# Rotated rows staged in a buffer of two pairs, three pairs ahead, and split into the ring of heads afterwards

### What does this kernel compute?

```python
h = _layernorm(x) * (1 + ca) + sa
c_q = _rmsnorm(h @ Wq_down, q_norm_w)                  # 48 latents
q = (c_q @ Wq_up);   q_rope = _apply_rope(h @ Wq_rope)  # 16 heads, 64 rotary columns each
c_kv = _rmsnorm(h @ Wkv_down, kv_norm_w)               # 64 latents
k = (c_kv @ Wk_up);  v = (c_kv @ Wv_up);  k_rope = _apply_rope(h @ Wk_rope)
scores = (q . k + q_rope . k_rope) * scale             # 512 x 512 for each batch and head
attn = softmax(scores);  out = (attn . v) @ Wout
x = x + ga * out
...                                                    # then the experts
```

### What was edited?

`fill` moves the rotated sums, unsplit, from `turns` (and the key latents from `kl_f`) into `rows_f`, which holds two pairs, with ten transfers of half the former size in place of twelve; it no longer waits for the ring. It runs three pairs ahead (`LEAD = 3`) in place of two. The query latents, already split, go into the ring by one transfer a head, four for each batch (`fill_latents`); the slots keep them for the batch. ScalarE's `high_rows` and VectorE's `low_rows` form the parts of one side of one head, at units 1 and 2 of each four, straight into the ring; `score_max` waits for the high parts and `score` for the low ones. A `turn` is placed one unit later in VectorE's order, a `rotate` one unit later in GpSimd's, and the first stage prepares three pairs in place of two.

```diff
-FILLS = 12
+FILLS = 10
+LEAD = 3
...
-        at[8 * p].append(("pr", 0, p + 2))
-        at[8 * p + 1].append(("pr", 1, p + 2))
-        at[8 * p + 2].append(("kl", p + 2))
+        at[8 * p].append(("pr", 0, p + LEAD))
+        at[8 * p + 1].append(("pr", 1, p + LEAD))
+        at[8 * p + 2].append(("kl", p + LEAD))
...
-        eo_hl = sb2("eo_hl", [P, 2, 2, SEQ], F32R)
-        kl_hl = sb2("kl_hl", [P, 2, SEQ], F32R)
+        rows_f = sb2("rows_f", [P, 2, 2, 2, SEQ])
+        kl_f = sb2("kl_f", [P, SEQ])
...
             def fill(i, r):
-                done, base = filled[r % 2], 2 * (r % 2)
...
-                    sp.wait_ge(s_score, UNITS * i + 8 * (r - 1))
...
+                done, z = filled[r % 2], r % 2
                 for w in range(2):
-                    sp.wait_ge(s_eol, 2 * pair_count(i, r) + w + 1)
+                    sp.wait_ge(s_eo, 2 * pair_count(i, r) + w + 1)
                     for x in range(2):
                         for h in range(2):
-                            sp.dma_start(qk_f[rows, base + h, x], eo_f[of, w]).then_inc(done, 16)
+                            sp.dma_start(rows_f[RD + 32 * w:RD + 32 * (w + 1), z, x, h],
+                                         turns[32 * (2 * x + h):32 * (2 * x + h + 1), 0, w]).then_inc(done, 16)
+                    if w == 0:
+                        sp.wait_ge(s_kl, pair_count(i, r) + 1)
+                        for h in range(2):
+                            sp.dma_start(rows_f[SPARE:RD, z, 1, h], kl_f[h * KL:h * KL + QL]).then_inc(done, 16)
+
+            def fill_latents(i, s):
...
+                    sp.wait_ge(s_score, UNITS * i + TB * (s - RING + 1))
+                sp.dma_start(qk[SPARE:RD, s % RING, 0].bitcast(F32).rearrange("p a t -> p (a t)").unsqueeze(1), latents)\
+                    .then_inc(q_lat[s % RING], 16)
...
             def score_max(i, k):
-                if q == 0 and s % 2 == 0:
-                    pe.wait_ge(filled[(s // 2) % 2], fills(i, s // 2))
+                if q == 0:
+                    pe.wait_ge(s_hi, 2 * (head_count(i, s) + 1))
...
             def score(i, w):
                 if c == 0:
+                    pe.wait_ge(s_lo, 2 * (head_count(i, s) + 1))
...
             def turn(i, k, t):
+                if w == 0 and (i is not None or r > 0):
+                    dve.wait_ge(filled[(r - 1) % 2], fills(i, r - 1))
...
+            def low_rows(i, s, x):
+                rows = of_rows(x)
+                dve.wait_ge(s_hi, 2 * head_count(i, s) + 2 - x)
+                dve.tensor_tensor(qk[rows, s % RING, x, 1, :], rows_f[rows, (s // 2) % 2, x, s % 2, :],
+                                  qk[rows, s % RING, x, 0, :].bitcast(F32), ALU.subtract).then_inc(s_lo, 1)
...
                     row_max(i, u + MAX_AHEAD)
-                    for t in AUX_AT[u]:
+                    if u % TB in (1, 2):
+                        low_rows(i, u // TB + LEAD, 2 - u % TB)
+                    for t in (AUX_AT[u - 1] if u > 0 else ()):
                         if t[0] == "pr":
                             turn(i, AUX_K[t], t)
...
-                    if u % 8 == 3:
-                        low_rotary(i, r, 0)
-                    if u % 8 == 4:
-                        low_rotary(i, r, 1)
-                        low_latents(i, AUX_K[("kl", r)], r)
...
+            def high_rows(i, s, x):
+                rows = of_rows(x)
+                if x:
+                    act.wait_ge(filled[(s // 2) % 2], fills(i, s // 2))
+                    if i is not None:
+                        act.wait_ge(s_score, UNITS * i + TB * (s - RING + 1) + 1)
+                act.activation(qk[rows, s % RING, x, 0, :], rows_f[rows, (s // 2) % 2, x, s % 2, :], ACT.Copy).then_inc(s_hi, 1)
...
                     exponentials(i, u + AHEAD)
-                    if u % 8 == 2:
-                        staging_free(i, r)
-                        high_rotary(i, r, 0)
+                    if u % TB in (1, 2):
+                        high_rows(i, u // TB + LEAD, 2 - u % TB)
                     if u % 8 == 3:
-                        high_rotary(i, r, 1)
-                        high_latents(i, AUX_K[("kl", r)], r)
+                        r = u // 8 + LEAD
+                        key_latents(i, AUX_K[("kl", r)], r)
...
                     low_probs(i, u + AHEAD)
-                    if u % 8 == 1:
-                        rotate(i, u // 8 + 2)
+                    if u % 8 == 2:
+                        rotate(i, u // 8 + LEAD)
```

More of the change, by code:

```diff
@@ L101, in aux_plan @@
     return at
-AUX_FIRST = [("pr", 0, 0), ("pr", 1, 0), ("kl", 0), ("pr", 0, 1), ("pr", 1, 1), ("kl", 1), ("sh", 0)]
+AUX_FIRST = [t for r in range(LEAD) for t in (("pr", 0, r), ("pr", 1, r), ("kl", r))] + [("sh", 0)]
 AUX_AT = aux_plan()
@@ L327, in program @@
         filled = [sem("filled0"), sem("filled1")]
+        q_lat = [sem(f"q_lat{j}") for j in range(RING)]
         s_score, s_max, s_exp, s_mm, s_sh, s_pv, s_norm, s_rinv = (sem(n) for n in
@@ L334, in program @@
         s_ol, m_h = sem("s_ol"), sem("m_h")
-        s_turn, s_eo, s_eoh, s_eol, s_klh, s_kll, s_ot, s_yg, s_x = (sem(n) for n in
-            ("s_turn", "s_eo", "s_eoh", "s_eol", "s_klh", "s_kll", "s_ot", "s_yg", "s_x"))
+        s_turn, s_eo, s_hi, s_lo, s_kl, s_ot, s_yg, s_x = (sem(n) for n in
+            ("s_turn", "s_eo", "s_hi", "s_lo", "s_kl", "s_ot", "s_yg", "s_x"))
         stored, mb_mm, mb_ev, ld_f = (sem(n) for n in
@@ L382, in read_out @@
             if t[0] == "kl":
-                return s_kll, pair_count(i, t[1]) + 1
+                return s_kl, pair_count(i, t[1]) + 1
             if t[0] == "ot":
@@ L398, in fills, with of_rows @@
             return 16 * FILLS * ((r // 2 if i is None else (PAIRS // 2) * i + r // 2) + 1)
+        def of_rows(x):
+            return slice(0, P) if x else slice(RD, P)
         def op_count(i, g, n):
@@ L510, in fill @@
             def fill(i, r):
-                done, base = filled[r % 2], 2 * (r % 2)
[L513 to L516, removed]
-                    sp.wait_ge(s_score, UNITS * i + 8 * (r - 1))
-                latents = lat_st[KL:LATENTS].bitcast(F32).rearrange("p z a t -> p z (a t)")[:, bass.ds(par, 1), :]
-                qk_f, eo_f, kl_f = qk[:].bitcast(F32), eo_hl[:].bitcast(F32), kl_hl[:].bitcast(F32)
@@ L527, in fill @@
                     for x in range(2):
                         for h in range(2):
-                            rows = slice(RD + 32 * w, RD + 32 * (w + 1))
-                            of = slice(32 * (2 * x + h), 32 * (2 * x + h + 1))
-                            sp.dma_start(qk_f[rows, base + h, x], eo_f[of, w]).then_inc(done, 16)
+                            sp.dma_start(rows_f[RD + 32 * w:RD + 32 * (w + 1), z, x, h],
+                                         turns[32 * (2 * x + h):32 * (2 * x + h + 1), 0, w]).then_inc(done, 16)
@@ new lines, in fill @@
+                    if w == 0:
[3 more added lines that the diff above has]
+            def fill_latents(i, s):
+                par = 0 if i is None else (i + 1) % 2
+                latents = lat_st[KL:LATENTS].bitcast(F32).rearrange("p z a t -> p z (a t)")[:, bass.ds(par, 1), :]
+                if i is None:
+                    sp.wait_ge(*((m_mm, 4) if s >= 2 else (wr_l, 1)))
+                else:
+                    sp.wait_ge(s_score, UNITS * i + TB * (s - RING + 1))
+                sp.dma_start(qk[SPARE:RD, s % RING, 0].bitcast(F32).rearrange("p a t -> p (a t)").unsqueeze(1), latents)\
+                    .then_inc(q_lat[s % RING], 16)
@@ L548, in _ @@
             store_modulations(2)
+            fill_latents(None, 0)
+            fill_latents(None, 1)
             fill(None, 0)
@@ L552, in _ @@
             fill(None, 1)
+            fill_latents(None, 2)
+            fill_latents(None, 3)
+            fill(None, 2)
             sp.wait_ge(p_st, 16 * (NB - 1))
@@ L559, in _ @@
             with sp.Fori(0, NB) as i:
-                sp.wait_ge(filled[0], fills(i, 0))
-                sp.wait_ge(filled[1], fills(i, 1))
+                for q in q_lat:
+                    sp.wait_ge(q, 16 * (i + 1))
                 sp.wait_ge(aux_done, aux_count(i, 0))
                 stage_latents((i + 1) % NB, (i + 1) % 2)
-                for r in range(2, PAIRS - 1):
+                for r in range(LEAD, PAIRS - 1):
                     fill(i, r)
@@ L567, in _ @@
                 stage_inputs((i + 1) % NB)
-                for r in range(PAIRS - 1, PAIRS + 2):
-                    fill(i, r)
+                fill(i, PAIRS - 1)
+                fill(i, PAIRS)
+                sp.wait_ge(staged_l, 16 * (i + 1))
+                fill_latents(i, H)
+                fill(i, PAIRS + 1)
+                fill_latents(i, H + 1)
+                fill_latents(i, H + 2)
+                fill(i, PAIRS + 2)
+                fill_latents(i, H + 3)
                 sp.dma_start(slots[bass.ds(i * (PADS * P), PADS * P)].rearrange("(s p) n -> p s n", p=P),
@@ L574, in _ @@
```

(87 more changed lines are left out.)

### What does the profiler show before the change?

How to read it: one execution, slowest core, us unless ns; L and a number is a source line. 1 busy time by engine, 2 the same in 40 slices (tenths; PEclk the granted TensorE clock), 3 DMA queues, 4 the chain that set the end, 5 groups by cost and what they waited for, 6 DMA issues and landing times.

```text
span 1334.7 us, 23838 instructions
## 1 busy us (share of the span) xinstructions
PE 994.3 (74%) x7315; PEld 793.7 (59%) x7316; DVE 744.9 (56%) x1632; ACT 564.1 (42%) x1068; POOL 670.1 (50%) x675
## 2 busy tenths in 40 slices
PE   4668687687778867877876877778355969999960
PEld 4555565565555645655655656556344958999950
DVE  5666455455445644554554455456847745666647
ACT  1215456445444544554464455445112423444420
POOL 4416455545545644654555455456405773555544
PEclk9788898888888988888989889889656988999985
DMA  5654323426432445243344524333862223333335
GB/s 186 241 150 110 73 56 83 116 56 171 91 67 56 110 88 149 70 99 68 70 97 95 155 56 93 75 87 75 255 198 72 106 107 111 117 117 117 116 113 230
DMA packets 64142, 150.25 MB, mean 113 GB/s; under 512 B 12399, under 2 KB 37366, under 8 KB 62030
## 3 DMA queue, kind: packets, MB, share of 16 engines
q1 hardware_dynamic: 57126, 131.09, 37.1%
q0 software_dynamic: 6912, 17.84, 3.8%
HBM read 47.43 MB, written 41.16 MB: 66 GB/s over the span
## 4 chain that ended last, share of the span: by engine, by line
PE 45%; SPq 14%; DVE 14%; DMA 10%; issue 10%; POOL 6%; ACT 1%; DVEq 0%; POOLq 0%; ACTq 0%
SPq L531 11%; PE bank L633 9%; PE bank L634 8%; DMA qk<-eo_hl 8%; PE bank L635 8%; PE bank L1015 5%; POOL slots L1809 5%; PE bank L765 4%; DVE eo_hl L1185 3%; PE bank L789 3%; SPq L524 3%; PE bank L736 2%; DVE kl_hl L1190 2%; DVE nmax L1209 1%; PE bank L987 1%
## 5 line engine op out<-in xcount | busy, mean ns | idle before, releaser
L1764 POOL TENSOR_TENSOR p_lo<-p_f,p_hi 128x512 f16<-128x512 f32 x259 | 313.8, 1216 | 358.2 <-ACT p_f L1572 357.5
L1209 DVE TENSOR_REDUCE nmax<-bank 128x1 f32<-128x512 f32 x264 | 180.6, 685 | 228.6 <-PE bank L765 225.2
L1567 ACT ACTIVATE p_hi<-bank,log_up 128x512 f16<-128x512 f32 x259 | 177.1, 684 | 199.7 <-PE bank L635 195.6
L765 PE MATMUL bank<-qk 128*128 128x512 f32 x264 | 135.7, 517 | 150.0 <-DMA qk<-eo_hl 148.6
L1572 ACT ACTIVATE p_f<-bank,log_up 128x512 f32<-128x512 f32 x259 | 175.6, 678 | 0.0
L789 PEld LDWEIGHTS bank<-vals,p_hi 128*128 128x128 f16 x2048 | 110.5, 98 | 78.4 <-issue 55.2
L789 PE MATMUL bank<-vals,p_hi 128*128 x2048 | 139.8, 195 | 17.2 <-POOL p_lo L1764 17.1
L765 PEld LDWEIGHTS bank<-qk 128*128 128x128 f32 x264 | 53.6, 204 | 157.1 <-issue 153.0
L1180 DVE TENSOR_TENSOR turns<-bank,trig_s 128x512 f32<-128x512 f32 x68 | 47.0, 691 | 148.3 <-PE bank L635 148.2
L1547 ACT ACTIVATE qk<-bank 1x512 fp32r<-1x512 f32 x65 | 37.6, 578 | 209.8 <-PE bank L736 209.8
L789 PE MATMUL bank<-vals,p_lo 128*128 x1024 | 121.9, 194 | 0.0
(11 more groups left out here) (236 smaller groups left out, 2278.7 us busy)
## 6 DMA issues: line engine op xcount, KB each, us to landing
qk<-eo_hl SPq DMA_DIRECT2D x272, 128.0 KB, 3.6
qk<-lat_st SPq DMA_DIRECT2D x68, 192.0 KB, 3.4
qk<-kl_hl SPq DMA_DIRECT2D x68, 192.0 KB, 3.6
slots<-pad SPq DMA_DIRECT2D x4, 2880.0 KB, 10.8
h<-slots SPq DMA_DIRECT2D x80, 144.0 KB, 2.1
w_hi<-parts SPq DMA_DIRECT2D x16, 512.0 KB, 7.7
w_raw<-in_w SPq DMA_DIRECT2D x4, 1408.0 KB, 10.3
h_st<-h_dram SPq DMA_DIRECT2D x4, 1024.0 KB, 4.8
```

The lines of the kernel that those rows point to most:

```text
L765: pe.matmul(max_bank[q % 2][:], qk[:, s % RING, 0, 0, q * P:(q + 1) * P], qk[:, s % RING, 1, 0, :], start=True, stop=True).then_inc(s_mm, 1)
L1209: dve.tensor_reduce(nmax[:, k % MAXES:k % MAXES + 1], max_bank[q % 2][:], AX_X, ALU.max, negate=True)\
L1567: act.activation(p_hi[:, u % TB, :], score_bank[u % 2][:], ACT.Exp, bias=log_up[:, 0:1], scale=SCALE)
L1764: pool.tensor_tensor(p_lo[:, u % TB, :], p_f[:, u % 2, :], p_hi[:, u % TB, :], ALU.subtract).then_inc(s_pl, 1)
```

### How long did it take before?

| | us |
|---|---|
| median of three runs | 1337.24 (1335.09 to 1338.97) |
| the profiled execution, its own time | 1336.55 |
| its span in the trace | 1334.7 |

### Faster or slower?

The edit cost 6.1% of the run time.

The kernel after took 1419.18 us (median of eight runs, 1415.75 to 1424.39), the one before, beside it, 1337.93 us: a ratio of 1.061, 95% interval 1.059 to 1.062. It is slower by 81 us.

A forecast was written before the change was run, and what follows sets the result against it. It took TensorE to be held up by a transfer: 4.8 and 2.5 us gained, 3.0 lost, net 4.3 us a pair, 138 us over 32 pairs, 1337 - 138 = 1199 us. Predicted 1200 us, range 1150 to 1250.

The forecast's parts named there:

- The wait for the transfer vanishes: TensorE, once a pair, waits for the last transfer into the ring of heads; claimed to vanish, 4.8 us a pair.
- The lower clock behind it vanishes too: TensorE's work in the 5.07 us behind the transfer's wait, at granted clock 0.50: claimed gain about 2.5 us a pair.
- VectorE now waits at each split for ScalarE's copy: VectorE's order: turns and GpSimd's rotation stand behind splits; TensorE loses about 3 us a pair, in pieces of 2 us or less.
- The added work: Four splits a pair replace two rotary ones and one of latents: 2.0 us more on VectorE, 1.3 us on ScalarE.
- The strongest way to the other side: VectorE's waits reach 4.8 us a pair with lower clock, plus 2.0 us of splits on half the pairs: 1369 us; slower 0.04.
- the start: First stage, ahead of the loop: gains a third pair, some 3 us, within the range.
- my net of 4.3: In the loop: 7.3 us gained less 3.0 us lost, 4.3 us a pair, 138 us over 32 pairs.

### Why was the prediction wrong?

I forecast 1200 us; the kernel took 1419 us, against 1338 before. The cause is a wait that the change puts into VectorE's order, with other work placed late behind it. The loop goes by units, each a block of 128 tokens of one head. VectorE's new split of a head's rows follows at once on ScalarE's copy of them, and ScalarE makes that copy only behind the exponentials of the scores that TensorE has just made. VectorE stood still for these copies 96 us in 504 us, and behind them, in its order, stood the turns and gated outputs (the read-outs that free TensorE's auxiliary banks, which the change had moved one unit later), the maxima and the outputs, for which TensorE then waited 111 us in the same stretch. With ScalarE's copies put ahead of the exponentials, and nothing else changed, the kernel took 1215.2 us; with the splits one unit later, and the fill waiting for the last split that reads its buffer, 1201.6 us. So taking the wait away is worth 204 to 218 us, of which at most some 37 us may be the splits themselves, which became shorter with it. The wait needs its partner: with the read-outs back in their own unit, splits and copies where the change had put them, and the same added wait of the fill, VectorE still waited 84 us in 504 us and the kernel took 1271.5 us, less than before the change.

Point by point:

- *The wait for the transfer vanishes, 4.8 us a pair.* Right. TensorE waited 95.9 us in 504 us for it before, and for no transfer after.
- *The lower clock behind it vanishes too, 2.5 us a pair.* Wrong: the new stalls brought it back. The granted clock was 0.88 to 0.89 in two stretches of 252 us of the loop (0.89 before), and 0.50 to 0.63, near its lower level of 1.2 GHz, in the 4.16 us behind each of the nine stalls of 3.8 us for the turns. It was 0.97 to 0.99, near 2.4 GHz, in the kernels of 1215.2 and 1201.6 us, in which the wait was taken away. The step counted the clock as a gain of the transfer's absence, when it comes only without such stalls, whatever they wait for.
- *VectorE now waits at each split for ScalarE's copy, and TensorE loses about 3 us a pair by that.* The mechanism was named, and its size, the 3 us, is the step that failed. TensorE waited 111 us for VectorE in 504 us, or 18.25 pairs of 27.6 us: 6.1 us a pair, more than the transfer had cost. The estimate had pieces of 2 us or less; the 18 waits for the turns were 2.7 us in the mean and up to 3.8 us. I had taken the waits as separate small delays. They close a ring: score, two exponentials (0.69 and 0.68 us), copy (0.63), split (0.69 to 1.3), turns (1.3), projection, and only then the next score, so each delay is passed round and ScalarE's next copy is late as well.
- *The shift of the read-outs by one unit* was in the diff, and I gave it no term. With the wait there it costs some 148 us (1270.5 us with the read-outs back in their unit), without the wait 36 us (1165.4 against 1201.6 us). Before the change the read-outs stood in their own unit.
- *The added work, 2.0 us a pair on VectorE.* It was 1.0 us: the four splits took 4.36 us a pair, the three before them 3.32 us. With all of the splits in place, a unit later, the kernel took 1201.6 us, so the work by itself doesn't set the time. Inside the ring it counts: with the splits cut to 8 of 512 columns they became 2.0 us a pair shorter in all, 64 us over 32 pairs, and the kernel 63 us faster (1355.8 us).
- *The strongest way to the other side: the new waits come to as much as the old one, each with the lower clock, 1369 us.* This is what came, and more: I gave it too little weight and 50 us too little. It left out the start: the stage ahead of the loop, which now prepares three pairs, became 16.4 us longer, where I had some 3 us. Its trace shows the second and the third pair's turns waiting for the transfers of the pair before, and two splits ahead of the first maxima; no run took this by itself, so it is read, not shown.

In the loop I forecast 4.3 us a pair less and 1.8 us more came, a miss of 6.1 us. The size of the wait (6.1 in place of 3.0) and the clock (nothing in place of 2.5) make 5.6 us of it by the readings above; the rest is open. With the copies early the loop took 685.4 us in place of 824.6, 4.35 us a pair less, close to my net of 4.3. That match is luck in part: in that kernel TensorE's waits for VectorE were 41.2 us in 504 us, 1.8 us a pair where I had 3.0, and it is not the kernel that I forecast.

The Trainium skill, "TensorE: Matmul & The Clock Gate", section "Architectural detail: the array is 16× 32×32, not 1× 128×128", says that ScalarE's and VectorE's queues run strictly in order. By that rule the turns could not pass the split, though their input was ready; the trace agrees: in one pair the projection ended at 433.7 us, VectorE idled 1.82 us for the copy, and the turns began at 439.0 us.

### What carries over to other kernels?

When work on two engines, in place of a transfer, becomes the last step before a third engine can go on, follow each new wait round to the engine that it feeds: a consumer placed in the same unit as its producer, behind that producer's largest work, makes every later instruction of the consumer wait as well. Put it a unit later, or the producer first; here that was the difference between 1419 and 1202 us. The shift of the read-outs by one unit cost 36 us where nothing in the order waited for a copy and 148 us where something did, so such edits are to be costed together.

### What did the runs show of the hardware?

A split of 128 x 512 on VectorE took 0.69 us at 438.40 us, where GpSimd was idle from 434.65 to 440.96 us, and 1.30 us at 424.07 us, where GpSimd was at work on `p_lo` as it began:

```profile
424.07 1.30 DVE L1214 TENSOR_TENSOR qk<-rows_f,qk 128x512 fp32r<-128x512 f32 x1 [1.83 <-ACT qk L1584]
```

GpSimd's rows around it in the kernel after (start, us, operation):

```profile
421.41 3.41 POOL L1791 TENSOR_TENSOR p_lo<-p_f,p_hi 128x512 f16<-128x512 f32 x3
425.76 1.15 POOL L1791 TENSOR_TENSOR p_lo<-p_f,p_hi 128x512 f16<-128x512 f32 x1 [0.94 <-ACT p_f L1597]
```

GpSimd's first row, three operations in one, ended at 424.82 us, and the split at 425.37 us, 0.55 us later. The same holds for all 72 splits between 208 and 712 us: the nine that began beside an idle GpSimd took 0.69 us, and each of the 63 others, which began while an operation on `p_lo` was running, ended 0.54 to 0.56 us after the end of that operation. Where the splits were cut to 8 columns, those that began beside an idle GpSimd took 0.17 us, and the 68 that began inside such an operation ended 0.01 to 0.03 us after it. By these rows a split stands still until the operation of GpSimd that was running at its start is over, and only the rest goes by its columns.

The Trainium skill, "SBUF — State Buffer", section "Who interferes with whom", says that a `tensor_tensor` with both inputs in SBUF contends with GpSimd's reads; these durations agree with it. Operations of VectorE that take at least one input from PSUM showed no such spread beside a busy GpSimd: all 18 of the outputs' low parts (`oT`, a `tensor_tensor` of 128 x 512) ran beside it and took 0.69 us, as did 83 of the 145 row maxima, of which none took more than 0.69 us. So a price of 1.32 us for a split, taken from the rows of before, holds only for splits that begin inside an operation of GpSimd.
